# Two causal attentions: TensorE weighs unit u-3 before it transposes unit u-2

## The edit

In every step TensorE's order becomes scores, weighing, transposes instead of scores, transposes, weighing. The spreading of the reciprocals of a finished output (`spread`) moves with the weighing. The units that each part works on, the buffers, the waits and the programs of the other engines stay as they are.

```diff
         for step in range(self.n + 3):
             if step < self.n:
                 scores(step)
-            if 0 <= step - 2 < self.n:
-                turn(step - 2)
             if step >= 3:
                 weigh(step - 3)
                 if self.ends_output(step - 3):
                     spread(self.output_of(b, step - 3))
+            if 0 <= step - 2 < self.n:
+                turn(step - 2)
         pe.wait_ge(self.rows_ready, self.first_output + (b + 1) * self.outputs)
```

## The program it belongs to

```python
def _L2_attn_ref(...):            # heads of 64; layer norm and biases around it
    scores = jnp.einsum('bqhe,bkhe->bhqk', q, k) * scale
    scores = jnp.where(causal, scores, -jnp.inf)
    pattern = jax.nn.softmax(scores, axis=-1)
    z = jnp.einsum('bhqk,bkhe->bqhe', pattern, v)
    attn_out = jnp.einsum('bqhe,hed->bqd', z, W_o) + b_o

def _L3_attn_ref(...):            # heads of 8
    attention = jnp.einsum('bhtd,bhkd->bhtk', q, k) + mask[None, None]
    x = jnp.einsum('bhtk,bhkd->bhtd', jax.nn.softmax(attention, axis=-1), v)
    out = jnp.einsum('bte,fe->btf', x.transpose(0, 2, 1, 3).reshape(B, T, E), out_proj_weight)

x = x + _L2_attn_ref(_layernorm(x, axis=-1), ...)
...
x = x + _L3_attn_ref(_layernorm(x, axis=-1), ...)
```

## The kernel as it stood

| what | value |
|---|---|
| median of 3 runs | 1587.68 us (1585.77 to 1588.03) |
| the profiled execution's own time | 1588.88 us |
| its span | 1586.7 us |
| TensorE (PE) busy | 1470.5 us, 93% of the span |
| VectorE (DVE) busy | 850.1 us, 54% |
| ScalarE (ACT) busy | 627.0 us, 40% |
| GpSimd (POOL) busy | 281.1 us, 18% |
| chain that ended last | PE 85%; issue 6%; DVE 6%; ACT 2% |

### One profiled run, no edit

How to read it: one execution, slowest core, us unless ns; L and a number is a source line. 1 busy time by engine, 2 the same in 40 slices (tenths; PEclk the granted TensorE clock), 3 DMA queues, 4 the chain that set the end, 5 groups by cost and what they waited for, 6 DMA issues and landing times.

```text
span 1586.7 us, 20669 instructions
## 1 busy us (share of the span) xinstructions
PE 1470.5 (93%) x7256; PEld 842.1 (53%) x7276; DVE 850.1 (54%) x2305; ACT 627.0 (40%) x1719; POOL 281.1 (18%) x335
## 2 busy tenths in 40 slices
PE   7999999799999999999899899999899984689999
PEld 5754444488744544556465545444565663445444
DVE  4743333546565633577675655444655579543533
ACT  2453222134466422256164454433665622003333
POOL 0232000335232300000000122069800002000000
PEclk9999999899999999999999898999898976688999
DMA  6001101000000010100000000010020001000010
GB/s 241 1 1 40 40 20 40 4 1 1 1 1 1 14 43 15 40 1 2 0 2 1 1 1 1 27 40 1 7 102 1 2 1 47 0 0 0 27 40 13
DMA packets 8277, 32.62 MB, mean 21 GB/s; under 512 B 1296, under 2 KB 2544, under 8 KB 7536
## 3 DMA queue, kind: packets, MB, share of 16 engines
q1 hardware_dynamic: 8176, 31.31, 5.5%
HBM read 30.52 MB, written 0.52 MB: 20 GB/s over the span
## 4 chain that ended last, share of the span: by engine, by line
PE 85%; issue 6%; DVE 6%; ACT 2%; POOL 1%; DMA 0%; POOLq 0%; SPq 0%; DVEq 0%; ACTq 0%
PE bank L197 75%; PE bank L530 5%; PE bank L719 3%; PE bank L558 1%; POOL arena L1090 1%; POOL arena L2178 1%; DVE arena L348 0%; ACT hidden L588 0%; POOL probs L2182 0%; DVE probs L629 0%; DMA early_params<-in_params_l0a 0%; DVE arena L1174 0%; DVE totals L820 0%; DVE h L294 0%; DVE arena L2208 0%
## 5 line engine op out<-in xcount | busy, mean ns | idle before, releaser
L197 PE MATMUL bank<-arena 128*128 128x96 f32 (+14 forms) x1596 | 282.8, 370 | 55.1 <-ACT probs L2121 14.3
L1736 DVE TENSOR_TENSOR arena<-arena,bank 128x512 f32<-128x512 f32 (+1 forms) x240 | 160.6, 686 | 288.5 <-PE bank L197 171.1
L197 PE MATMUL bank<-h,expert_weights 128*128 128x512 f32 (+1 forms) x536 | 265.9, 601 | 0.0
L197 PE MATMUL bank<-arena,expert_weights 128*128 128x512 f32 (+1 forms) x480 | 237.7, 592 | 1.0 <-DVE arena L1736 0.2
L197 PEld LDWEIGHTS bank<-arena 128*128 128x128 f32 (+5 forms) x1596 | 159.8, 177 | 143.6 <-issue 76.0
L197 PEld LDWEIGHTS bank<-h,expert_weights 128*128 128x128 f32 (+1 forms) x536 | 101.6, 191 | 126.2 <-issue 123.7
L197 PE MATMUL bank<-turned_probs,arena 128*64 128x128 f32 (+4 forms) x1152 | 156.5, 318 | 1.4 <-DVE turned_probs L753 1.2
L197 PEld LDWEIGHTS bank<-arena,expert_weights 128*128 128x128 f32 (+1 forms) x480 | 91.0, 190 | 109.5 <-issue 96.0
L1625 ACT ACTIVATE arena<-bank 128x512 f32<-128x512 f32 (+1 forms) x112 | 66.8, 597 | 198.1 <-PE bank L197 198.1
L851 POOL TENSOR_TENSOR probs<-probs,totals 128x308 f32<-128x308 f32 (+1 forms) x112 | 87.2, 779 | 300.8 <-DVE totals L821 300.5
L588 ACT ACTIVATE probs<-probs,peaks 128x128 f32<-128x128 f32 (+3 forms) x128 | 70.5, 552 | 106.2 <-DVE peaks L629 105.6
(11 more groups left out here) (271 smaller groups left out, 2126.9 us busy)
## 6 DMA issues: line engine op xcount, KB each, us to landing
expert_weights<-in_l0f_experts SPq DMA_DIRECT2D x8, 768.0 KB, 4.4
expert_weights<-in_l1f_experts SPq DMA_DIRECT2D x8, 544.0 KB, 3.6
expert_weights<-in_l2f_experts SPq DMA_DIRECT2D x8, 512.0 KB, 3.5
early_params<-in_dft SPq DMA_DIRECT2D x2, 2048.0 KB, 10.1
expert_weights<-in_l3f_experts SPq DMA_DIRECT2D x8, 512.0 KB, 3.5
early_params<-in_params_l2a SPq DMA_DIRECT2D x1, 2061.5 KB, 10.9
params_l3x<-in_params_l3x SPq DMA_DIRECT2D x1, 1288.5 KB, 13.3
early_params<-in_params_l0x SPq DMA_DIRECT2D x1, 1024.5 KB, 7.6
```

What stands on the lines that cost most here:

```text
L197: return self.nc.tensor.matmul(out, lhsT, rhs, start=start, stop=stop, skip_group_check=True)
L1736: v.tensor_tensor(self.slot(k), self.slot(k), other, ALU.mult).then_inc(self.hidden_ready, 1)
```

## A guess before measuring

The prediction took TensorE to bound both attentions. About +13 us at the tight places and +2.5 us at the sequence ends, clock unchanged, summed to about +15 us: 1602 us, range 1595 to 1609.

## Measured

Slower: a run takes 0.65% more time than it did.

| kernel | median | range, runs |
|---|---|---|
| before | 1586.72 us | 1582.36 to 1590.72, 6 |
| changed | 1597.24 us | 1594.86 to 1598.1, 6 |

The change makes the kernel slower by 10.5 us. The ratio is 1.0065, with a 95% interval of 1.0047 to 1.0083. Span of the profiled executions: 1586.7 us before, 1595.9 us after.

A forecast was written before the change was run, and what follows sets the result against it.

The forecast's parts named there:

- The main cause: Both attentions, behind the scores: the weighing needs both sides, so it waits for ScalarE's copy of side 1; about +13 us.
- The size of one place: Behind the unit of tiles 0 and 1: wait of 0.66 or 0.69 us, less 0.25 us won back, some 0.4 us.
- the number of places: One tight place per three units: 32 places (8 pairs, 2 sequences, 2 attentions), about +13 us together.
- The end of each sequence: Last weighing directly behind the last transposes and their copy, uncovered: an estimated 0.6 us, four times, +2.5 us.
- The clock should stay: Whole kernel: the clock was expected to stay, with no term for it in the sum.
- The other side: Weighing nearly always finds copies ready; two thirds of the transposes' 24.6 us waits won: 1571 us; faster by over 0.2%: 0.07.

The follow-up runs named there:

- the second pair: Both kernels, unchanged, traced again: sequences 339.2 us before and 357.4 us changed, the rest 1239.4 and 1243.3 us.

## Afterwards

### Why the prediction was right, and where its terms were off

**The main cause, which the prediction named.** The two heads of a pair are the two sides of a unit, and in each step VectorE copies the transposes of side 0 and ScalarE those of side 1. The prediction said that the weighing, put directly behind the scores, needs the copies of both sides, and that ScalarE makes its copy only behind its exponentials. This is what the runs show: the change moves no work, and it takes 17.2 us more in the four sequences of the two attentions (354.5 us instead of 337.3) because the weighing waits for ScalarE's copy of side 1. In front of the weighings TensorE's idle time rose from 2.8 to 28.7 us, and that copy ends 25.0 us of it. With the copy moved ahead of half of ScalarE's exponentials, only in the tight step (the one whose exponentials are those of tiles 0 and 1), the wait there disappeared, the cycle of three units fell from 9.16 to 8.82 us in the first attention and from 8.67 to 8.15 us in the second, about what the kernel before took (8.84 and 8.20 us), and the kernel from 1597.2 to 1590.3 us. The Trainium skill, "TensorE: Matmul & The Clock Gate", section "Architectural detail: the array is 16× 32×32, not 1× 128×128", says that ScalarE and VectorE take their instructions strictly in order. By that rule, the traces agree: the transposes of one such unit ended at 725.28 and VectorE's copy of side 0 at 725.54, while ScalarE's copy of 0.46 us began only at 726.14, behind the tight step's exponentials.

**The size of one place was right, the number of places was not.** The prediction took a wait of 0.66 to 0.69 us, less the 0.25 us of waits that the transposes lose: 0.4 us at 32 places, 13 us. TensorE's wait at the tight place measured 0.62 us in the first attention. In the second it was 0.44 us, and the weighing one step earlier started 0.21 us late; with ScalarE's copy moved ahead in the other steps instead, those 0.21 us went, the wait at the tight place became 0.65 us, and the cycle stayed at 8.67 us. A cycle became longer by 0.32 us in the first attention and by 0.47 us in the second, 0.39 us in the mean. But a sequence of eight pairs holds only six whole cycles between its entry and its end, so there were 24 places: 12 x 0.32 + 12 x 0.47 = 9.4 us.

**The end of each sequence was mis-sized by a factor of three.** The prediction saw only the last weighing wait, for an estimated 0.6 us a sequence, 2.5 us in all. Three weighings wait, because behind the last scores nothing is left to lie between transposes and weighing: 0.99, 0.66 and 0.77 us, less some 0.5 us of waits that the old order had there. It came to 1.9 to 2.0 us a sequence, 7.8 us in all. With the old order of transposes and weighing put back at the ends alone, the end of a sequence took 8.0 to 8.1 us again and the kernel 1591.4 us; with the new order at the ends alone, it took 9.0 us more than the kernel before. The two errors, 3.6 us too much in the body and 5.3 us too little at the ends, nearly cancelled: that the forecast sum, 15 us, came near the 17 to 18 us of the sequences is luck.

**A term that was left out.** The entry of each sequence of the first attention takes 0.35 us longer, 0.7 us in all: its first weighing waits 1.08 us for ScalarE's copy.

**"The clock should stay" was too simple, and one difference stays open.** By the sequences the change costs 17 to 18 us, by the medians 10.5 us (ratio 1.0065, 1.0047 to 1.0083). Outside the sequences the same kernel differs from one execution to the next: the kernel before took 1246.3 us there in one trace and 1239.4 us in another, the changed one 1238.3 and 1243.3 us. In the kernel before, the last stage of experts alone took 133.1 us when its first 20 us had a mean granted clock of 0.57 of 2.4 GHz, and 126.9 us at 0.91. So much of the 8 us that the first pair of traces gives back outside the attentions can be scatter of the clock; 3.3 us of it lie ahead of the first attention, where no changed instruction has run, and the second pair gives nothing back.

Two things speak against chance alone. In each of the four kernels with the changed order in the body of the sequences, the median lies less far above the kernel before than the sequences of its one trace do (against the first trace of the kernel before), by 6.5 to 7.3 us: the changed kernel 10.5 against 17.2 us, with the old order at the ends 4.7 against 11.2, with ScalarE's copy earlier in the tight step 3.6 against 10.9, in the other steps 10.3 against 17.2. The kernel with the changed order at the ends alone lies 9.0 us above in both. And the stretch between the two attentions took 244.4 to 245.3 us in all five traces with the changed order in the body, and 246.3 to 249.2 us in the three without it. Whether the changed order shortens what follows by a few microseconds, and how, no run here settles.

**The other side.** The prediction's way to a faster kernel, 1571 us, was that the transposes lose their 24.6 us of waits for exponentials. They did lose them, down to 5.2 us. It did not help, since the order of TensorE's work within a step only chooses which of two consumers stands at the point where ScalarE is late, and the new one needs more: the transposes could begin with side 0, while the weighing needs both sides.

### What to carry to other kernels

Where two pieces of an engine's work can stand at a point at which another engine is late, put the one there that needs less of the late engine, and cost the new order by the last of everything that it needs, not by the wait that it removes. Count the entry and the end of a software pipeline by themselves: there the work that covered a handoff is missing, and a reordering that costs 0.3 to 0.5 us a cycle cost 2 us at each end. A wait that repeats in a cycle is worth removing only if it closes the cycle: taking away a wait of 0.2 us elsewhere in it made the next one longer by as much.

### What was not expected of the hardware

The granted clock fell within a sequence in one of the two executions of the changed kernel. There, in its second trace, TensorE idled 1.41 us in front of the scores, 0.77 us in front of the next weighing, and from there on the same kinds of instruction took longer:

```profile
1153.22 0.85 PE L197 MATMUL bank<-bent,arena 128*32 128x128 f32 x12 [0.44 <-ACT bent L618]
1154.00 1.09 PE L530 MATMUL bank<-consts,probs 128*128 128x128 f32 x8
1156.50 1.13 PE L197 MATMUL bank<-arena 32*128 32x512 f32 x4 [1.41 <-DVE peaks L629]
1158.40 1.45 PE L197 MATMUL bank<-turned_probs,arena 128*32 128x128 f32 x16 [0.77 <-ACT turned_probs L618]
1159.78 1.54 PE L530 MATMUL bank<-consts,probs 128*128 128x128 f32 x6
1161.25 1.65 PE L197 MATMUL bank<-arena 32*128 32x128 f32 x8
1162.83 1.50 PE L197 MATMUL bank<-bent,arena 128*32 128x128 f32 x12
```

The twelve multiplications of a weighing took 0.85 us at the first line and 1.50 us at the last, at granted clocks of 1.00 and 0.50 of 2.4 GHz. At the same place of the first trace, with idle times of 0.90 and 0.77 us, the mean granted clock of the 10 us was 1.00. This sequence took 83.6 us instead of 80.7. The clock was low at a sequence's start too, for a time that varied: the first 20 us of the last sequence had a mean granted clock of 0.74 in the changed kernel and of 0.57 with ScalarE's copy made earlier in the steps of tiles 0 and 1, and there the first cycles took some 2.7 us longer (17.27 us from the first scores to the second scoring of tile 3, instead of 14.55). So a gain of a few microseconds in a kernel like this is smaller than what one execution's clock can give or take, and cycles read from the timeline tell the cost of an order within its stage more surely than one pair of spans.
